# Another drain order, expert biases from a w2 row and an owner table, and a longer lag in a transformer layer with experts

### What does this kernel compute?

```python
def layer(x):                                   # x: 16 x 512 x 128, f32
    x = x + layernorm(attention(layernorm(x)))  # 16 heads of 8, rotary, causal
    return x + layernorm(moe(layernorm(x)))

def moe(x):                                     # xf: 8192 tokens of 128
    scores = softmax(xf @ gate_w + gate_b)      # 16 experts
    top_vals, top_idx = top_k(scores, 2)
    cw = (one_hot(top_idx, 16) * top_vals[..., None]).sum(axis=1)
    h = einsum('td,edh->teh', xf, w1) + b1      # h: 176 wide
    g = einsum('td,edh->teh', xf, w3) + b3
    y = einsum('teh,ehd,te->td', silu(h) * g, w2, cw) + cw @ b2
    z = silu(xf @ sw1 + sb1) * (xf @ sw3 + sb3) @ sw2 + sb2   # shared expert, 352 wide
    return y + z
```

### What does the change do?

The edits, cut to their core:

- SyncE's store of the shared expert's output moves to the head of its iteration, and the last one goes behind the fetches of the first expert blocks.
- `DRAIN` has another order; `FILL` is 8 in place of 16, and the first call of `kept_busy` has `FILL` in place of `2 * FILL` matmuls.
- b2 becomes row 89 of the second half of w2, with a row of ones in the transposed activations `e_aT`, which get buffers of their own; the bias matmul of `down` goes.
- b1 and b3 lie in 48 rows (3 parts x 16 experts). A table `blk_own` (48 x 144) holds 1 where an expert owns a block; its column, repeated over 128 columns, is the bias matmul's weights, and this matmul now opens the accumulation, ahead of the wait for the transposed rows.
- A second matrix `prior`, with ones below the diagonal alone, gives the first block of each expert; one more small matmul and one more VectorE step make the table.
- `a_across` runs two blocks behind the first layer (one before), `down` and the scaling three (two before).

```diff
-FILL = 16
+FILL = 8
...
 DRAIN = (
-    "v3.2@-1 v3.3@-1 chosen@-2 heads3@-1 K place Y d0 d1 W d2 d3 zstats U0 zrstd Z G0 U1 residual G1 rstats U2 "
-    "rrstd G2 rnormal rX rL choose rexp d4 d5 d6 d7 H0 H1 H2 D chosen K@-1 counts@-1 place@-1 blocks@-1 d0@-1 "
-    "d1@-1 d2@-1 d3@-1 d4@-1 d5@-1 d6@-1 d7@-1 U0@-1 ends@-1 U1@-1 rows@-1 U2@-1 G0@-1 G1@-1 G2@-1 H0@-1 H1@-1 "
+    "v3.2@-1 v3.3@-1 chosen@-2 heads3@-1 K place Y d0 d1 W d2 zstats U0 G0 zrstd Z d3 U1 residual G1 H0 rstats U2 "
+    "rrstd rnormal rX rL G2 choose rexp H1 d4 d5 H2 d6 d7 chosen K@-1 counts@-1 place@-1 blocks@-1 ends@-1 D "
+    "d0@-1 d1@-1 d2@-1 d3@-1 d4@-1 d5@-1 d6@-1 d7@-1 U0@-1 rows@-1 U1@-1 U2@-1 G0@-1 G1@-1 H0@-1 G2@-1 H1@-1 "
     "H2@-1 D@-1 "
 )
...
             def body(i):
                 e = i % 2
+                if exists(i, -3):
+                    sp.wait_ge(s_out_ready, i - 2)
+                    apart(sp)
+                    sp.dma_start(shared_v[i - 3], s_out[:]).then_inc(s_stored, 16)
                 if exists(i, -1):
                     wait(sp, x1_ready, i - 1)
                     apart(sp)
                     sp.dma_start(xr[:], x_v[i - 1]).then_inc(xr_in, 16)
...
-                if exists(i, -3):
-                    sp.wait_ge(s_out_ready, i - 2)
-                    apart(sp)
-                    sp.dma_start(shared_v[i - 3], s_out[:]).then_inc(s_stored, 16)
...
-            sp.wait_ge(s_out_ready, B)
-            apart(sp)
-            sp.dma_start(shared_v[B - 1], s_out[:]).then_inc(s_stored, 16)
             sp.wait_ge(p_done, 4)
...
             for j in range(ROUND):
                 block_in(0, j)
+            sp.wait_ge(s_out_ready, B)
+            apart(sp)
+            sp.dma_start(shared_v[B - 1], s_out[:]).then_inc(s_stored, 16)
...
+                    sp.dma_start(w2_sb[HALF:HALF + 1, :, 1, :], b2.rearrange("(o e) d -> o e d", o=1)).then_inc(w2_in, 16)
...
-        e_aT = [view(s_h[n], F32, [2, P], INTER)[0:HALF] for n in range(2)]
+        e_aT = [sb(f"e_aT{n}", [3 * P // 4, 2, P]) for n in range(2)]
...
+            for n in range(2):
+                nc.vector.memset(e_aT[n][P // 2:3 * P // 4, :, :], 1.0).then_inc(ones_filled, 1)
...
-                nc.vector.tensor_scalar(past[:], iota_blk[0:E, :], last_blk[:, 0:1], None, ALU.is_ge).then_inc(p_past, 1)
+                nc.vector.tensor_scalar(past[:], iota_blk[0:NPART * E, :], last_blk[:, 0:1], None, ALU.is_ge).then_inc(p_past, 1)
+                dve.wait_ge(p_past, 1)
+                nc.vector.scalar_tensor_tensor(out=blk_own[:], in0=iota_blk[0:NPART * E, :], scalar=last_blk[:, 1:2], in1=past[:],
+                                               op0=ALU.is_ge, op1=ALU.subtract).then_inc(p_owned, 1)
...
                 o = wide[k % 2][:, 1, 0:P]
-                for half in range(2):
-                    nc.tensor.matmul(o, e_aT[k % 2][:, half, :], w2_sb[:, expert, half, :], start=(half == 0), stop=False)
-                nc.tensor.matmul(o, onesb[0:NPART, :], bias_rows[:, expert, 2 * INTER:], start=False, stop=True).then_inc(e_down, 1)
+                nc.tensor.matmul(o, e_aT[k % 2][0:HALF, 0, :], w2_sb[0:HALF, expert, 0, :], start=True, stop=False)
+                nc.tensor.matmul(o, e_aT[k % 2][0:HALF + 1, 1, :], w2_sb[:, expert, 1, :], start=False, stop=True).then_inc(e_down, 1)
...
-                    pe.wait_ge(e_xT_ready, n + 1)
                     if not (isinstance(n, int) and n < 2):
                         pe.wait_ge(e_gated, n - 1)
                     o = wide[k % 2][:, 0, 0:2 * INTER]
-                    nc.tensor.matmul(o, e_xT[k % 2][:], w13_sb[:, of[BG + k], :], start=True, stop=False)
-                    nc.tensor.matmul(o, onesb[0:NPART, :], bias_rows[:, of[BG + k], 0:2 * INTER], start=False, stop=True).then_inc(e_up, 1)
+                    nc.tensor.matmul(o, free_ap(blk_own[:, n:n + 1], [[0, P]]), bias_rows[:], start=True, stop=False)
+                    pe.wait_ge(e_xT_ready, n + 1)
+                    nc.tensor.matmul(o, e_xT[k % 2][:], w13_sb[:, of[BG + k], :], start=False, stop=True).then_inc(e_up, 1)
...
-                    if not (isinstance(n, int) and n < 1):
-                        a_across(n - 1, k + 1)
-                    if not (isinstance(n, int) and n < 2):
-                        down(n - 2, k, of[BG + k - 2])
+                    if n >= 2:
+                        a_across(n - 2, k)
+                    if n >= 3:
+                        down(n - 3, k + 1, of[BG + k - 3])
...
-            kept_busy(2 * FILL)
+            kept_busy(FILL)
             x_across(0, 0, 0, 0)
```

More of the change, by code:

```diff
@@ L393, in program @@
         w13_sb = view(qk4, F32, [E, 2 * INTER])
-        w2_sb = view(front, F32, [E, 2, P])[0:HALF]
+        w2_sb = view(front, F32, [E, 2, P])[0:HALF + 1]
         sw1_sb = sb("sw1_sb", [P, sw1.shape[1]])
@@ L408, in program @@
         before = sb("before", [P, P], BF16)
-        upto = sb("upto", [E, E], BF16)
+        upto = sb("upto", [E, NPART, E], BF16)
+        prior = sb("prior", [E, NPART, E], BF16)
         onesb = sb("onesb", [P, P], BF16)
-        bias_rows = sb("bias_rows", [NPART, E, WIDE], BF16)
+        bias_rows = sb("bias_rows", [NPART * E, 2 * INTER], BF16)
+        blk_own = sb("blk_own", [NPART * E, NBLK], BF16)
         sb2_rows = sb("sb2_rows", [NPART, P], BF16)
@@ L436, in program @@
         spare_b = sb("spare_b", [E, P], BF16)
-        last_blk = sb("last_blk", [E, 1])
-        past = sb("past", [E, NBLK], BF16)
+        last_blk = sb("last_blk", [NPART * E, 2])
+        past = sb("past", [NPART * E, NBLK], BF16)
         blk_f = view(xnT[0], F32, [NBLK])
@@ L505, in program @@
         p_experts = sem("p_experts")
+        p_owned = sem("p_owned")
+        ones_filled = sem("ones_filled")
         p_done = sem("p_done")
@@ L548, in program @@
         N_FW = 16 * (6 + 2 * NCH)
-        N_IDENT = 10
+        N_IDENT = 11
         GROUPS = NBLK // BG
@@ L613, in body @@
                     sp.wait_ge(qk_transposed, B)
-                    sp.dma_start(w2_sb[:, :, 0, :], w2[:, 0:HALF, :].rearrange("e h d -> h e d")).then_inc(w2_in, 16)
-                    sp.dma_start(w2_sb[:, :, 1, :], w2[:, HALF:, :].rearrange("e h d -> h e d")).then_inc(w2_in, 16)
+                    sp.dma_start(w2_sb[0:HALF, :, 0, :], w2[:, 0:HALF, :].rearrange("e h d -> h e d")).then_inc(w2_in, 16)
+                    sp.dma_start(w2_sb[0:HALF, :, 1, :], w2[:, HALF:, :].rearrange("e h d -> h e d")).then_inc(w2_in, 16)
+                    sp.dma_start(w2_sb[HALF:HALF + 1, :, 1, :], b2.rearrange("(o e) d -> o e d", o=1)).then_inc(w2_in, 16)
                 if i == B - 1:
@@ L718, in _ @@
         def _(pool):
-            for m, s in ((ident, 0.0), (identb, 0.0), (maskneg, 0.0), (before, 1.0), (upto, 1.0), (onesb, 1.0)):
+            for m, s in ((ident, 0.0), (identb, 0.0), (maskneg, 0.0), (before, 1.0), (upto, 1.0), (prior, 1.0), (onesb, 1.0)):
                 nc.gpsimd.memset(m[:], s).then_inc(ident0, 1)
             nc.gpsimd.memset(mhalf[:], -0.5).then_inc(ident0, 1)
-            pool.wait_ge(ident0, 7)
+            pool.wait_ge(ident0, 8)
             nc.gpsimd.iota(blank[:], pattern=[[TOPK * P, 2 * SPARE + ROW]], base=(TS - TOPK * P) * P, channel_multiplier=TOPK,
@@ L742, in _ @@
                                     pattern=[[1, P]], channel_multiplier=-1).then_inc(ident_ready, 1)
-            nc.gpsimd.affine_select(out=upto[:], in_=upto[:], compare_op=ALU.is_ge, fill=0.0, base=0,
-                                    pattern=[[1, E]], channel_multiplier=-1).then_inc(ident_ready, 1)
+            for matrix, compare in ((upto, ALU.is_ge), (prior, ALU.is_gt)):
+                nc.gpsimd.affine_select(out=matrix[:], in_=matrix[:], compare_op=compare, fill=0.0, base=0,
+                                        pattern=[[0, NPART], [1, E]], channel_multiplier=-1).then_inc(ident_ready, 1)
             def inverse_deviation(out_, var, added, before, done, sums=vareps):
@@ L910, in body @@
                     for r in range(NPART):
-                        act.dma_start(bias_rows[r:r + 1, :, :], bias_parts[0:E, r, :]).then_inc(bias_kept, 16)
+                        act.dma_start(bias_rows[r * E:(r + 1) * E, :], bias_parts[0:E, r, 0:2 * INTER]).then_inc(bias_kept, 16)
                         act.dma_start(sb2_rows[r:r + 1, :], bias_parts[E:E + 1, r, 2 * INTER:]).then_inc(bias_kept, 16)
@@ L1003, in a_back @@
                     act.wait_ge(e_down, n - 1)
-                nc.scalar.activation(e_aT[k % 2][:], score[k % 2][0:HALF, 0:2 * P].rearrange("p (a b) -> p a b", a=2),
+                nc.scalar.activation(e_aT[k % 2][0:HALF, :, :], score[k % 2][0:HALF, 0:2 * P].rearrange("p (a b) -> p a b", a=2),
                                      ACT.Copy).then_inc(e_aT_ready, 1)
@@ L1015, in experts @@
                     nc.scalar.activation(e_th[k % 2][:], wide[k % 2][:, 0, 0:INTER], ACT.Tanh, scale=0.5).then_inc(e_tanh, 1)
-                    if not (isinstance(n, int) and n < 1):
```

(38 more changed lines are left out.)

### What does the profiler show before the change?

The page is one execution under the profiler, slowest core; times in us unless marked ns, Lnnn a source line. Parts: engine busy times, 40 slices in busy tenths (PEclk is TensorE's granted clock), DMA queues, the critical chain, the costliest instruction groups (busy, mean ns, idle before and its releaser), DMA issues. The chain is left out here.

```text
span 1450.3 us, 27884 instructions
## 1 busy us (share of the span) xinstructions
PE 1223.7 (84%) x8695; PEld 714.5 (49%) x8695; DVE 965.3 (67%) x2385; ACT 742.9 (51%) x1569; POOL 821.1 (57%) x1045
## 2 busy tenths in 40 slices
PE   1379999989999899899988999998469999999910
PEld 1245555554555545455455555553335555555510
DVE  6378898778787787878877767663214444444467
ACT  0116665647546565565655646657214444444424
POOL 1524556747666576665765646447534555555557
PEclk9559999999999999999999989899689999999965
DMA  2321322321223213233133222404031343333256
GB/s 74 122 89 44 110 76 66 110 80 57 89 79 92 85 57 89 79 94 84 56 91 99 70 71 62 104 20 125 22 89 52 100 119 96 97 93 97 80 165 194
DMA packets 135290, 126.14 MB, mean 87 GB/s; under 512 B 17321, under 2 KB 126187, under 8 KB 130539
## 3 DMA queue, kind: packets, MB, share of 16 engines
q1 hardware_dynamic: 122326, 104.53, 24.7%
q0 software_dynamic: 8704, 18.11, 3.6%
q10 hardware_dynamic: 4116, 1.72, 0.4%
HBM read 78.06 MB, written 45.42 MB: 85 GB/s over the span
## 5 line engine op out<-in xcount | busy, mean ns | idle before, releaser
L929 ACT ACTIVATE values<-score 128x512 f32<-128x512 f32 (+1 forms) x704 | 376.1, 557 | 218.5 <-PE score L1429 211.2
L1245 DVE TENSOR_REDUCE mx<-wide 128x2 f32<-128x1024 f32 (+3 forms) x384 | 390.7, 1042 | 72.2 <-PE wide L1470 67.3
L808 POOL TENSOR_SCALAR_AFFINE_SELECT values<-values 128x512 f32<-128x512 f32 x256 | 176.3, 695 | 299.5 <-ACT values L929 296.9
L1468 PE MATMUL wide<-qk 72*128 72x512 bf16 (+3 forms) x1024 | 256.1, 318 | 23.3 <-DVE mx L1245 21.5
L1429 PE MATMUL score<-qk 75*128 75x512 bf16 (+3 forms) x1024 | 247.2, 311 | 30.0 <-ACT s_out L967 24.2
L863 POOL DMA_INDIRECT token_scratch<-spread,e_id x144 | 141.0, 979 | 136.9 <-DVE spread L1290 86.0
L1470 PE MATMUL wide<-maskneg,identb 128*128 128x128 bf16 x1024 | 205.2, 229 | 0.0
L1439 PE MATMUL heads_ps<-values 128*32 128x512 f32 (+3 forms) x2048 | 189.8, 448 | 0.5 <-issue 0.3
L1429 PEld LDWEIGHTS score<-qk 75*128 75x128 bf16 x1024 | 85.8, 99 | 176.9 <-ACT values L929 68.7
L797 POOL DMA_INDIRECT sorted_scratch<-zr,places x128 | 132.0, 1031 | 47.6 <-issue 30.1
L1468 PEld LDWEIGHTS wide<-qk 72*128 72x128 bf16 x1024 | 104.2, 102 | 93.5 <-DVE mx L1245 32.4
(11 more groups left out here) (181 smaller groups left out, 2057.9 us busy)
## 6 DMA issues: line engine op xcount, KB each, us to landing
qk<-parts_scratch SPq DMA_DIRECT2D x192, 192.0 KB
parts_scratch<-spread SPq DMA_DIRECT2D x16, 768.0 KB, 8.8
qk<-sorted_scratch SPq DMA_DIRECT2D x144, 66.0 KB
front<-token_scratch SPq DMA_DIRECT2D x16, 512.0 KB, 3.9
xt<-attn_x SPq DMA_DIRECT2D x16, 256.0 KB
xr<-attn_x SPq DMA_DIRECT2D x16, 256.0 KB
x_scratch<-z SPq DMA_DIRECT2D x16, 256.0 KB, 6.3
shared_scratch<-s_out SPq DMA_DIRECT2D x16, 256.0 KB
```

Of the source, the lines that this page charges most:

```text
L808: nc.gpsimd.affine_select(out=prob[n][:, :, 0:P], in_=prob[n][:, :, 0:P], compare_op=ALU.is_ge, fill=0.0, base=0, pattern=[[0, HG], [1, P] ...
L929: nc.scalar.activation(free_ap(prob[kb][:, hs_[0], :], [[1, N * len(hs_)]]), score[SCORE_RING.buffer(b, step)][:, 0:N * len(hs_)], ACT.Exp ...
L1245: nc.vector.tensor_reduce(mx[:, h0:h0 + len(hs_), j:j + 1], src, axis=AX.X, op=ALU.max).then_inc(p1_max, 1)
L1468: nc.tensor.matmul(o, q4[e][0:ROWS, h, j * P:(j + 1) * P], k4[e][0:ROWS, h, 0:L], start=True, stop=False)
```

### How fast was the old version?

| what | value |
|---|---|
| median of 3 runs | 1455.04 us (1450.55 to 1455.91) |
| profiled execution | 1452.08 us; span of its trace 1450.3 us |
| TensorE (PE) busy | 1223.7 us, 84% of the span |
| VectorE (DVE) / GpSimd (POOL) / ScalarE (ACT) busy | 965.3 / 821.1 / 742.9 us |
| TensorE in 1130 to 1250 us, inside the expert loop | 120.00 of 120.00 us busy, granted clock 1.00 |
| TensorE in 1010 to 1030, 1030 to 1050, 1060 to 1070 us, in the drain | 13.24 of 20, 5.59 of 20, 0.28 of 10 us busy |
| last stage | 1400 to 1450 us, TensorE idle |

### What happened to the run time?

The edit saved 3.3% of the run time.

The changed kernel takes 1405.6 us (median of 9 runs, 1394.49 to 1411.55) against 1453.3 us (10 runs): ratio 0.9668, 95% interval 0.9640 to 0.9696, so some 48 us less. The profiled execution took 1409.7 us with a span of 1408.0 us, 42.3 us less than the span of before.

What follows compares the result with a forecast made beforehand. The prediction took TensorE to bound the expert loop, with no waits there. From 1455 us it took 21 for that loop, 16 for the drain and 2 for the main loop: 1416 us, range 1400 to 1432.

Steps and rivals of the forecast that it cites:

- TensorE is the limit of the expert loop: Expert loop: TensorE never waits there; one block takes 2.05 us from transpose to transpose.
- The closing bias matmul holds 0.15 us, 22 us in all: Expert loop, end of a block's second layer: moving this K=3 matmul into w2 saves 144 blocks x 0.15 = 22 us.
- A longer lag buys nothing, since no wait is there to hide: Expert loop: a lag of one block more was counted as no gain, as TensorE never waits there.
- Nothing for the new first layer: Expert loop, first layer: its bias keeps a matmul, now with 48 rows and ahead of the wait; nothing counted.
- The drain list gives 9 us: Drain before the expert loop: first GpSimd product before the residual statistics, second inverse deviation one scatter earlier; about 9 us.
- Fewer filling matmuls ahead of the loop give 7 us, as the wait for the first blocks' landing does not replace them: End of the drain: 16 filling matmuls remain of 48, 3.5 us for 10.5; first blocks fetched before the last shared store.
- The store moved on SyncE gives 2 us: Main loop: TensorE lost 24.2 us behind the shared output's copy; the reordered store, holding back two loads, may relieve 2 us.
- The longer tail of the loop costs 1 us: End of the expert loop: a longer tail takes about 1 us off the 22 us gained.
- The rival that would undo the gain: broadcast weights and the bias at the head cost 0.3 us a block: Expert loop: stride-zero load of 48 rows and bias at the head cost 43 us, giving about 1459 us; chance slower 0.02.

### Why was the prediction right in direction and too small?

The forecast was 1416 us and 39 us less, in a range of 1400 to 1432; the kernel took 1405.6 us, 48 us less. That the sum came so near is in part luck: the loop with its tail gave 31 us where 21 were counted, the drain 11 of 16, and the 2 of the main loop were not seen.

The main cause is the expert loop: 33.0 of the 42.3 us between the two traces. Its base is the closing bias matmul of the second layer (bf16, 3 rows, among f32 matmuls of 88 to 128 rows) that became a row of w2. With this alone on the kernel before, a block fell from 2.06 to 1.75 us; with one such matmul put back into the changed kernel it rose from 1.82 to 2.12. That gain of 0.3 us a block, 44 us over 144 blocks, is kept only in part: alone the row brought 16.8 us in the loop, since 31 blocks were late, by 25.6 us in all. With the longer lag and the bias at the head of the first layer, as in the change, it is 33.0 us.

- *TensorE is the limit of the expert loop.* Right before the change. At 1.75 us a block it holds no longer: TensorE waited up to 1.66 us for the gating of VectorE behind a late ScalarE.
- *The closing bias matmul holds 0.15 us, 22 us in all.* The mis-sized term: it measured 0.30 us. The 0.15 us from its start to the next transpose left out 0.10 us ahead of it, by which the last f32 pass had to be through (0.21 us to the bf16 start against 0.11 to the next f32 pass), and 0.05 us behind the next transpose, whose weights were not loaded ahead. With two such matmuls in a row the second cost 0.06 us, so most of the price lies in the change of form, of type or of rows; the runs do not part the two. From 3 to 48 rows in the first layer's bias a block did not change (1.75 and 1.76 us). The Trainium skill, TensorEngine Tiling (Array Packing), Key Properties, says that changing the tiling mode, and not just the tile, drains TensorE. It does not say whether a matmul of 3 rows among fuller ones is such a change, and no run here shows it.
- *A longer lag buys nothing, since no wait is there to hide.* Wrong, and the step that failed in kind: it read the waits of the old pace. At the new pace the longer lag goes with a shorter loop, by 5.4 us with the bias at the head (263.8 to 258.4 us; 3.4 against another kernel with the loop of the changed one, 260.4 us) and by 9.1 us with the bias behind (274.6 to 265.5). Of those 9.1 some 6.8 are the granted clock, which fell to half for 13.6 us in the one trace and not in the other; that the lag kept it up is not shown.
- *Nothing for the new first layer.* It costs 0.07 us a block (1.75 to 1.82), and still the loop is shorter with it, by 10.8 us with the old lag (some 6.8 of them the clock) and 7.1 us with the longer one, for fewer blocks come late. Why fewer is not shown: the slower block alone, or the bias that runs ahead of the wait for the transposed rows.
- *The drain list gives 9 us*, a figure for which the forecast gave no sum. Right: 7.9 us between the traces from the drain's start to the last shared copy; with the old list put back in the changed kernel this stretch was some 9 us longer (65.4 against 56.1).
- *Fewer filling matmuls ahead of the loop give 7 us, as the wait for the first blocks' landing does not replace them.* Half of it: from the last shared copy to the first transpose 7.9 us after and 11.1 before, 3.1 us unrounded. The fetch waits for the tail writes (blank rows behind each expert's tokens), which SyncE issues behind a store of the shared output that the new list made late against them; with that store behind the tail writes TensorE did not wait between its fillings. As it is, TensorE waited 2.5 us for the landing, and the eight filling matmuls behind that took 3.0 us where the first eight took 1.9. With the old list and lag in the changed kernel, where the landing came in time, the filling gave its 6.9 us (11.1 to 4.2).
- *The store moved on SyncE gives 2 us.* Not seen: both traces reach the drain at 1011.5 us, and TensorE's wait for the shared copy was 31.7 us after, 24.2 before. In six more traces it was 33.2 to 33.6 us, with the store in either place, so its place does not set that wait. With the store put back the ratio was 0.973 (0.9695 to 0.9765) against 0.967 (0.964 to 0.9696), which settles nothing.
- *The longer tail of the loop costs 1 us.* 1.9 us.
- The medians lie 48 us apart, the two traces 42. Kernels with the same main loop reached the drain anywhere from 1011.4 to 1023.5 us, so a trace can be off by that; the rest stays open.
- *The rival that would undo the gain: broadcast weights and the bias at the head cost 0.3 us a block.* They cost 0.07 us; the load of the broadcast weights takes 0.09 us, as that of the 3-row matmul did.

### What carries over to other kernels?

A small bf16 matmul among f32 matmuls cost 0.30 us here, where a second one right behind it cost 0.06: price such a matmul by the distance between the starts of its neighbours with and without it, not by the distance from its start to the next. When a matmul goes from the engine that limits a loop, look at what the other engines take at the new pace, for waits that the old pace hid come out, and a stall cost more than its length here where the clock fell behind it. A deeper lag can be worth its price then, even if no wait shows before: here it went with a loop shorter by 3 to 5 us.

### What did the runs show that was not expected?

- At 2.06 us a block no block is late. At 1.75 us ScalarE started a tanh up to 2.3 us later than its inputs show (1.9 us at 1154.13 us), with no releaser in the trace; a copy in the drain started 3.5 us late during tail writes. The cause is open.
- The late tanhs are not spread by chance. Those over 0.2 us behind their inputs all stand in the third block of a group of four with the old lag (15 and 15 in two kernels), and all in the fourth with the longer lag (9, 18 and 23 in three). At 2.06 to 2.18 us a block there are at most one in a trace. Once a group, behind the scaling and so one block later with the longer lag, SyncE fetches the rows of a later group, and such a fetch was under way from 1152.52 us in the stall at 1154.13 us. That makes the fetch the first suspect; no run took it away, and how it would hold ScalarE is not shown.
- Behind a TensorE wait of 1.66 us the granted clock went from 1.00 to 0.53 and 0.50, that is from 2.4 to 1.2 GHz, for nearly 7 us; the block with the wait took 3.8 us and the two behind it 3.4 and 3.2, in place of 1.75. A wait of 1.64 us in the same loop was followed by no fall, another of 1.64 us by 3.4 us at 0.50. In the drain the clock was 1.00 in the first filling and 0.63 in the second, after 2.5 us of waiting.
